# First half of the columns projected first in the opening, and a reordered finish of the last batch, in an attention and feed-forward kernel

**Profiler page.** The page is one execution under the profiler, slowest core; times in us unless marked ns, Lnnn a source line. Parts: engine busy times, 40 slices in busy tenths (PEclk is TensorE's granted clock), DMA queues, the critical chain, the costliest instruction groups (busy, mean ns, idle before and its releaser), DMA issues.

```text
span 1704.5 us, 24688 instructions
## 1 busy us (share of the span) xinstructions
PE 1683.5 (99%) x8608; PEld 1423.3 (84%) x8608; DVE 1186.8 (70%) x2026; ACT 1015.0 (60%) x1350; POOL 504.7 (30%) x563
## 2 busy tenths in 40 slices
PE   8999999999999999999999999999999999999998
PEld 6888888888888888888888887888888888888887
DVE  6888878888878888888887876455455454545454
ACT  5977877877877877877877776141413132323231
POOL 4544444544544544544544440000000000000000
PEclk9999999999999999999999999999999999999999
DMA  5556555555545555545556654300000000000000
GB/s 156 136 126 160 134 130 147 136 131 144 136 127 147 136 132 143 137 129 145 137 131 167 145 132 132 148 13 25 1 25 1 25 1 26 1 25 1 25 1 25
DMA packets 76700, 162.75 MB, mean 95 GB/s; under 512 B 28256, under 2 KB 28640, under 8 KB 76576
## 3 DMA queue, kind: packets, MB, share of 16 engines
q1 hardware_dynamic: 67216, 127.98, 30.5%
q10 hardware_dynamic: 8352, 29.50, 5.3%
q0 software_dynamic: 1008, 3.67, 0.5%
HBM read 68.97 MB, written 20.19 MB: 52 GB/s over the span
## 4 chain that ended last, share of the span: by engine, by line
PE 92%; issue 2%; POOL 2%; DMA 1%; ACT 1%; DVE 1%; SPq 0%; POOLq 0%; ACTq 0%; DVEq 0%
PE bank L1158 19%; PE bank L1083 14%; PE pair L1236 14%; PE pair L1235 14%; PE pair L1140 6%; PE pair L1139 6%; PE bank L1172 5%; PE pair L1225 3%; PE pair L1226 3%; PE bank L1114 3%; PE bank L1252 2%; PE bank L1253 2%; DMA Dp<-work 1%; POOL rs L425 1%; PE bank L1075 1%
## 5 line engine op out<-in xcount | busy, mean ns | idle before, releaser
L1236 PE MATMUL pair<-hl,f 128*128 128x512 f32 x1024 | 398.4, 389 | 0.0
L1235 PE MATMUL pair<-hh,f 128*128 128x512 f32 x1024 | 398.4, 389 | 0.0
L572 ACT ACTIVATE P<-pair,sh 128x1024 f32<-128x1024 f32 x256 | 286.1, 1117 | 144.6 <-PE pair L1140 137.3
L798 DVE TENSOR_TENSOR Pl<-P,Ph 128x1024 fp32r<-128x1024 f32 x256 | 316.0, 1235 | 73.0 <-ACT Ph L577 71.2
L1158 PE MATMUL bank<-Ph,V 128*128 128x512 f32 x1024 | 362.8, 395 | 4.0 <-ACT work L583 2.4
L623 ACT ACTIVATE hr<-pair,ct 128x512 f32<-128x512 f32 x128 | 88.3, 690 | 360.1 <-PE pair L1236 360.1
L1083 PE MATMUL bank<-w,xh 128*128 128x512 f32 (+1 forms) x1016 | 281.2, 339 | 1.3 <-DVE qk L769 1.2
L577 ACT ACTIVATE Ph<-P 128x1024 fp32r<-128x1024 f32 x256 | 271.7, 1061 | 8.1
L1158 PEld LDWEIGHTS bank<-Ph,V 128*128 128x128 f32 x1024 | 192.4, 188 | 51.3 <-issue 3.1
L425 POOL TENSOR_TENSOR rs<-ss,half 128x8 f32<-128x8 f32 x124 | 231.4, 1866 | 10.4
L1235 PEld LDWEIGHTS pair<-hh,f 128*128 128x128 f32 x1024 | 192.2, 188 | 40.0 <-issue 0.2
(11 more groups left out here) (126 smaller groups left out, 2731.7 us busy)
## 6 DMA issues: line engine op xcount, KB each, us to landing
stack<-turned SPq DMA_DIRECT2D x127, 384.0 KB, 5.9
stack<-turned SPq DMA_DIRECT2D x127, 256.0 KB, 5.7
work<-rows SPq DMA_DIRECT2D x128, 128.0 KB, 3.0
raw<-in_h ACTq DMA_DIRECT2D x16, 512.0 KB, 6.2
xr<-in_h ACTq DMA_DIRECT2D x16, 512.0 KB, 5.0
f<-raw ACTq DMA_DIRECT2D x12, 512.0 KB, 5.5
f<-raw SPq DMA_DIRECT2D x10, 512.0 KB, 9.2
xr<-in_x SPq DMA_DIRECT2D x8, 512.0 KB, 9.0
```

The source lines that it names most:

```text
L572: e.activation(M.P[:, i % 2, :], M.SB[i % 2][:, :], ACT.Exp, bias=M.sh[:, h:h + 1]).then_inc(S["exp"])
L798: e.tensor_tensor(M.Pl[:, u % 4, :], M.P[:, u % 2, :], M.Ph[:, u % 4, :].bitcast(f32), ALU.subtract).then_inc(S["pl"])
L1235: e.matmul(ps, w, M.hh[src][:, k, :].bitcast(to), start=k == 0, stop=False)
L1236: d = e.matmul(ps, w, M.hl[src][:, k, :].bitcast(to), start=False, stop=k == KH - 1)
```

**Old kernel.**

| what | value |
|---|---|
| time, median of 3 runs | 1706.24 us (1705.73 to 1706.93) |
| the profiled execution's own time | 1706.31 us |
| its span | 1704.5 us |
| TensorE busy | 1683.5 us, 99% |
| VectorE busy | 1186.8 us, 70% |
| ScalarE busy | 1015.0 us, 60% |
| GpSimd busy | 504.7 us, 30% |
| TensorE busy in 12.60 to 27.00 us | 12.51 of 14.40 us |
| TensorE busy in 60 to 400 us | 339.33 of 340.00 us |
| TensorE busy in 1690.00 to 1704.50 us | 8.01 of 14.50 us |

**Reference program.**

```python
def _layernorm(x, axis=-1, eps=1e-05):
    m = jnp.mean(x, axis=axis, keepdims=True)
    v = jnp.var(x, axis=axis, keepdims=True)
    return (x - m) / jnp.sqrt(v + eps)

# x (8, 512, 256) float32; 16 heads of 64; all weights float32
def attention(x, w_q, w_kv, w_out, b_out, scale):
    q = heads(x @ w_q)                      # (8, 16, 512, 64)
    k, v = map(heads, jnp.split(x @ w_kv, 2, axis=-1))
    q = q / jnp.maximum(jnp.linalg.norm(q, axis=-1, keepdims=True), 1e-12) * jnp.exp(scale)
    k = k / jnp.maximum(jnp.linalg.norm(k, axis=-1, keepdims=True), 1e-12)
    attn = jax.nn.softmax(jnp.einsum('bhid,bhjd->bhij', q, k), axis=-1)
    return merge(jnp.einsum('bhij,bhjd->bhid', attn, v)) @ w_out + b_out

def feed_forward(x):                        # ternary weights, hidden width 1024
    h = silu((x @ w1.T) * s1) * ((x @ w2.T) * s2)
    h = gelu((h @ h1.T) * t1)               # exact gelu
    h = gelu((h @ h2.T) * t2)
    return (h @ w3.T) * s3

x = x + _layernorm(attention(_layernorm(x)))
x = x + _layernorm(feed_forward(_layernorm(x)))
```

**Modification.** In the opening the columns of the first pair of heads (256 of 512) are projected, squared, summed and clamped for all four tiles before those of the second pair. The low halves of the first two weight pieces are made in two parts, 256 columns and the other 512, and both stand behind the norm of the first batch; those of the third and fourth piece move behind the first pair's scaling of tiles 1 and 3. Each pair has its own clamp on GpSimd, over 8 columns of sums in place of one over 16.

In the last batch TensorE does the last hidden block's product of tile 0 after two blocks of tile 1. VectorE takes the mean off tiles 1 to 3 before their root is there, and one instruction then multiplies by the root and adds the residual. Tile 0 is normalised and added on GpSimd. The output is stored in three transfers (tiles 0 and 1, tile 2, tile 3) in place of two. Other batches' last products keep their order.

```diff
@@ -389,8 +389,9 @@
         load_xv(b)
-    for t0, t1 in ((0, NT - 1), (NT - 1, NT)):
-        q.wait_ge("x2", NT * (B - 1) + t1)
+    for t0, t1 in ((0, 2), (2, 3), (3, 4)):
+        q.wait_ge("x2p", 1)
+        q.wait_ge("x2", NT * (B - 1) + t1 - 1)
         e.dma_start(M.out[B - 1][:, t0:t1, :], M.xv[:, (B - 1) % 2, t0:t1, :]).then_inc(S["last"], 16)
@@ -431,10 +432,9 @@
         ss, rs = M.ss[:, u:u + 2, own], M.rs[:, u:u + 2, own]
-        if pair == 0:
-            q.wait_ge("ssum", u + 2)
-            e.tensor_scalar_max(M.ss[:, u:u + 2, :], M.ss[:, u:u + 2, :], TINY).then_inc(S["smax"], 2)
-        q.wait_ge("smax", u + 2)
+        q.wait_ge("ssum" if pair else "ssuma", u + 2)
+        e.tensor_scalar_max(ss, ss, TINY).then_inc(S["smax" if pair else "smaxa"], 2)
+        q.wait_ge("smax" if pair else "smaxa", u + 2)
         e.tensor_tensor(rs, ss, M.half[:, 0:8].rearrange("p (a b) -> p a b", a=2), ALU.pow
@@ -473,6 +473,18 @@
+    def first_norm():
+        q.wait_ge("rd4", B)
+        e.tensor_scalar(M.yf[:, 0, :], M.yf[:, 0, :], M.mv2[:, 0, 0:1], M.rd2[:, 0:1], ALU.subtract, ALU.mult
+                        ).then_inc(S["yn4p"])
+    def first_add():
+        x = M.xv[:, (B - 1) % 2, 0, :]
+        q.wait_ge(f"x1{(B - 1) % 2}", 16 * ((B - 1) // 2 + 1))
+        q.wait_ge("yn4p", 1)
+        e.tensor_tensor(x, x, M.yf[:, 0, :], ALU.add).then_inc(S["x2p"])
@@ -516,9 +528,13 @@
         last_root(t)
+        if t == 0:
+            first_norm()
+        elif t == 1:
+            first_add()
     q.wait_ge(f"store{B % 2}", 16 * (B // 2))
     q.wait_ge(f"store{(B - 1) % 2}", 16 * (B // 2 - 1))
-    q.wait_ge("last", 32)
+    q.wait_ge("last", 48)
@@ -550,6 +566,16 @@
+    def first_square(u, pair):
+        half, cols = slice(256 * (u % 2), 256 * (u % 2) + 256), slice(256 * pair, 256 * pair + 256)
+        q.wait_ge("qk" if pair else "qka", u + 1)
+        if u < 2:
+            q.wait_ge("ssuma", (u + 3) * pair)
+        else:
+            q.wait_ge("ssum" if pair else "ssuma", u - 1)
+        e.activation(M.sq[:, half], qk_bank(M, u)[:, cols], ACT.Square).then_inc(S["sq" if pair else "sqa"])
@@ -633,11 +659,11 @@
     x_high(0, 1)
-    square(0)
-    square(1)
+    for t in range(NT):
+        first_square(t, 0)
     split_w(2)
-    square(2)
-    square(3)
+    for t in range(NT):
+        first_square(t, 1)
     split_w(3)
@@ -750,6 +776,13 @@
+    def first_split(n, rest):
+        cols = slice(256, 768) if rest else slice(0, 256)
+        q.wait_ge("wh", WPOS[n])
+        e.tensor_tensor(M.wl[:, 0, n, cols], M.stage[n][:, cols], M.wh[:, 0, n, cols].bitcast(f32),
+                        ALU.subtract).then_inc(S["wl" if rest else "wla"])
@@ -759,6 +792,13 @@
+    def first_sums(u, pair):
+        half, own = slice(256 * (u % 2), 256 * (u % 2) + 256), slice(4 * pair, 4 * pair + 4)
+        q.wait_ge("sq" if pair else "sqa", u + 1)
+        e.reduce_sum(M.ss[:, u, own], M.sq[:, half].rearrange("p (h d) -> p h d", d=DH), AX.X
+                     ).then_inc(S["ssum" if pair else "ssuma"])
@@ -774,6 +814,7 @@
         q.wait_ge("rq" if pair else "rqa", t + 1)
+        q.wait_ge("sq", t + 1)
         e.tensor_tensor(M.qk[:, 0, t, cols].rearrange("p (h d) -> p h d", d=DH),
@@ -935,25 +976,43 @@
+    def last_centre(t):
+        q.wait_ge("ln4b", NT * (B - 1) + t + 1)
+        e.tensor_scalar(M.yf[:, t, :], M.yf[:, t, :], M.mv2[:, t, 0:1], 1.0, ALU.subtract, ALU.mult
+                        ).then_inc(S["yn4"])
+    def last_add(t):
+        x = M.xv[:, (B - 1) % 2, t, :]
+        q.wait_ge(f"x1{(B - 1) % 2}", 16 * ((B - 1) // 2 + 1))
+        q.wait_ge("yn4", NT * (B - 1) + t)
+        q.wait_ge("rd4", B + t)
+        e.scalar_tensor_tensor(out=x, in0=M.yf[:, t, :], scalar=M.rd2[:, t:t + 1], in1=x, op0=ALU.mult, op1=ALU.add
+                               ).then_inc(S["x2"])
...
         ln1(0, t)
-    split_w(0)
     for t in range(NT):
         ln1b(0, t)
-    split_w(1)
+    first_split(0, 0)
+    first_split(1, 0)
     x_low(0, 0)
     x_low(0, 1)
+    first_split(0, 1)
+    first_sums(0, 0)
+    first_split(1, 1)
+    first_sums(1, 0)
     scales()
-    head_sums(0)
-    head_sums(1)
-    split_w(2)
-    head_sums(2)
-    head_sums(3)
+    first_sums(2, 0)
+    first_sums(3, 0)
+    for t in range(NT):
+        first_sums(t, 1)
     first_scale(0, 0)
     first_scale(1, 0)
-    split_w(3)
+    split_w(2)
     first_scale(2, 0)
     first_scale(3, 0)
+    split_w(3)
     v_low(0)
@@ -1049,11 +1108,14 @@
             x3_low(b + 1)
-    finish4(B - 1, 0)
-    for t in range(1, NT):
+    for t in range(NT):
         finish4(B - 1, t)
-        finish4b(B - 1, t - 1)
-    finish4b(B - 1, NT - 1)
+        if t == 2:
+            last_add(1)
+        if t:
+            last_centre(t)
+    last_add(2)
+    last_add(3)
@@ -1074,6 +1136,13 @@
+    def project_half(t, k, c0, c1, ps):
+        xs = slice(t * 128, (t + 1) * 128)
+        for n, (l, r) in enumerate(((M.xh, M.wh), (M.xl, M.wh), (M.xh, M.wl))):
+            d = e.matmul(ps, l[:, k, xs], r[:, 0, k, c0:c1], start=k == 0 and n == 0, stop=k == 1 and n == 2,
+                         skip_group_check=True)
+        return d
@@ -1086,13 +1155,31 @@
         b, qd, t = u // (4 * NT), u // NT % 4, u % NT
-        if u >= NT - 1:
+        if u >= NT:
             wait_bank(q, ("qk", u))
...
         q.wait_ge("wl", WQ[qd])
-        project(t, qd, 0, 512, qk_bank(M, u)).then_inc(S["qk"])
+        if u < NT:
+            q.wait_ge("sqa", u + 1)
+        c0 = 0 if u >= NT else 256
+        project(t, qd, c0, 512, qk_bank(M, u)[:, c0:512]).then_inc(S["qk"])
+    def first_tiles(u):
+        for t in (u, u + 1):
+            if t == NT - 1:
+                wait_bank(q, ("qk", t))
+        for k in range(2):
+            q.wait_ge("xh", k + 1)
+            q.wait_ge("xl", k + 1)
+            q.wait_ge("wh", WPOS[k])
+            q.wait_ge("wla", k + 1)
+            for t in (u, u + 1):
+                d = project_half(t, k, 0, 256, qk_bank(M, t)[:, 0:256])
+                if k:
+                    d.then_inc(S["qka"])
@@ -1237,21 +1324,23 @@
         src, to = b % 2, kind(rounded)
-        for t in range(NT):
-            ts = slice(t * 128, (t + 1) * 128)
-            ps = last_bank(M, b, t)
-            for k in range(KH):
-                q.wait_ge("hl", hcount(b, 2, k))
-                if t == 0 and k == 0:
-                    q.wait_ge("yb", 2 * NQ)
-                    q.wait_ge("ev", NG)
-                    q.wait_ge("wy", NT * b)
-                q.wait_ge(f"f{F5 + k // 4}", 16)
-                w = M.f5[:, k, :].bitcast(to)
-                e.matmul(ps, M.hh[src][:, k, ts].bitcast(to), w, start=k == 0, stop=False)
-                d = e.matmul(ps, M.hl[src][:, k, ts].bitcast(to), w, start=False, stop=k == KH - 1)
-            d.then_inc(S["w3"])
+        order = [(t, k) for t in range(NT) for k in range(KH)]
+        if b == B - 1:
+            order.insert(KH + 1, order.pop(KH - 1))
+        q.wait_ge("yb", 2 * NQ)
+        q.wait_ge("ev", NG)
+        q.wait_ge("wy", NT * b)
+        for t, k in order:
+            ts, ps = slice(t * 128, (t + 1) * 128), last_bank(M, b, t)
+            q.wait_ge("hl", hcount(b, 2, k))
+            q.wait_ge(f"f{F5 + k // 4}", 16)
+            w = M.f5[:, k, :].bitcast(to)
+            e.matmul(ps, M.hh[src][:, k, ts].bitcast(to), w, start=k == 0, stop=False)
+            d = e.matmul(ps, M.hl[src][:, k, ts].bitcast(to), w, start=False, stop=k == KH - 1)
+            if k == KH - 1:
+                d.then_inc(S["w3"])
@@ -1296,6 +1385,8 @@
     turn_idle(6)
+    first_tiles(0)
+    first_tiles(2)
     for t in range(NT):
```

**Forecast.** TensorE, 99% busy, bounds the long middle; chains of small steps set the opening and tail. 1706.2 less 1.9 and 1.1 gives about 1703.2, put at 1703.0 us as the delayed split may cost less; range 1701.6 to 1704.6.

**Effect.** New time over old: 0.9973, so close to no change.

| | before | after |
|---|---|---|
| median, 13 runs each | 1706.24 us (1704.94 to 1708.73) | 1702.56 us (1700.86 to 1704.83) |
| profiled execution, span | 1704.5 us | 1703.0 us |
| profiled execution, own time | 1706.31 us | 1704.83 us |

The ratio after to before is 0.9973, 95% interval 0.9966 to 0.9980. The medians differ by 3.68 us (0.22%), inside that interval. The profiled execution of the changed kernel was the slowest of its 13, 2.3 us above their median, so its span understates the change; where those 2.3 us lie is part of the reading.

What follows compares the result with a forecast made beforehand.

Steps and rivals of the forecast that it cites:

- 1.9 us from the opening: Opening: the low half of the turned keys moves from 24.70 to about 22.8, 1.9 us earlier.
- 1.1 from the tail: Tail: the last store starts 1.1 us earlier, after 1.3 us off the last add and 0.2 given back.
- What a chain loses there should come through whole: Opening and tail: single chains of small steps set the time, so time cut there shortens the kernel in full.
- The norm freed of the split ahead of it: Opening: without the 0.96 us weight split ahead, the first batch's norm, transposes and x splits start about 1.0 us earlier.
- The first sums at GpSimd: Opening: with half the columns first, two tiles' sums reach GpSimd near 14.8 instead of 17.35, about 2.5 us earlier.
- GpSimd's clamp, power and scale keep their lengths: Opening: these steps take as long as before, so scaling of tiles 2 and 3 moves from 22.90 to about 20.4.
- The fourth weight split ahead of the turned keys: Opening: this 0.96 us VectorE split now precedes the turned keys' low half and gives back some gain, 0.6 us.
- The tail, forecast 1.3 us less at the last add: Tail: filling TensorE's gap and moving a scale and an add off VectorE bring the last add 1.3 us forward.
- The four matmuls in TensorE's gap: Before the last hidden block's product: four 256-column matmuls of tile 1 fill TensorE's wait, worth 0.48 us.
- tile 0's scale and add, moved to GpSimd: Tail: one scale (0.41 us) and one add of about that length leave VectorE for GpSimd.
- The last root was to hide behind a centre and an add: Tail: the last tile's root, 0.64 us, runs hidden behind a centre and an add.
- The third store gives back 0.2 us: End of tail: the extra store takes some 0.6 us to issue, half of 1.19, before the last, costing 0.2 us.

**Why the prediction was right, and which of its terms were off.**

The forecast was 1703.0 us, 1.9 us from the opening and 1.1 from the tail, against 1706.24. Measured: 1702.56 us, ratio 0.9973 (0.9966 to 0.9980). The direction and the two places were right. The opening is the main cause, worth more than forecast; the tail came out near its sum by luck, through two errors that cancel.

**Main cause: the opening, some 3 us of lead that is kept.** With the opening changed alone the kernel took 1703.58 us against 1707.23 (ratio 0.9980, 0.9971 to 0.9988), its first exponential started at 24.68 in place of 27.80, and the last gelu, over 1660 us later, still came 2.69 us ahead. The forecast was 1.9 us. With the tail changed alone the kernel took 1706.12 us (ratio 0.9994, 0.9984 to 1.0004).

**The rows that the forecast was worked out from came from one execution, and a late one.** The kernel with the tail changed alone has the old opening's program, and its trace shows the clamp at 16.47 and the scaling of tiles 2 and 3 at 22.04, where the trace before has 17.35 and 22.90. In the trace before the first weight piece reached ScalarE's split 0.27 us later (6.61 against 6.34), and the 14 transposes of TensorE behind the norm took 3.79 us (2.30 and 1.49) in place of 2.56 (1.74 and 0.82), at a granted clock of 1.00 in both; no edit explains that, and its cause is not shown. So the leads up to the first sums are given against both.

**"What a chain loses there should come through whole" held on average, and not in each execution.** The changed kernel's profiled run brought only 0.43 of its 2.92 us to the last gelu. About 1.5 us went where TensorE's granted clock was down for some 3.5 us near 1037 us, in a part of the program that the change leaves alone. Over eight traces that unchanged middle took 1660.11 to 1664.82 us. The change is seen in medians, and at fixed points of the traces.

**The norm freed of the split ahead of it, forecast 1.0 us, "and the transposes and x splits with it": right for the norm, open for what follows.** The norm starts at 7.36 in place of 8.36 (8.09 with the tail alone). With only the norm put ahead of the two whole splits the first exponential came 0.96 us earlier than in the trace before, but against the trace of the tail alone the x splits ended 0.08 us earlier (11.73 against 11.81), and so did the scaling of tiles 2 and 3 start. By itself this step brought between 0.1 and 1.0 us. The two whole splits then stood between the norm and the x splits instead, and VectorE worked without a wait from 7.42 to 11.73; the change puts only their first 256 columns there.

**The first sums at GpSimd, forecast 2.5 us earlier, at 14.8: mis-sized, 3.48 against the trace before and 2.60 against the other.** With the opening alone changed GpSimd's first step there, the clamp of the sums, started at 13.87, where the old opening had it at 17.35 and at 16.47. TensorE's first projection came at 10.59 (12.59 before, 11.91 with the tail alone), because the norm was earlier and because the new order asks only for the first half of x, and its low half was just done, where the old one waited for both (the second took 0.69 us). From there to the clamp the halved steps saved another 1.3 to 1.5 us (3.28 in place of 4.56 or 4.76).

**"GpSimd's clamp, power and scale keep their lengths": failed, for 0.36 us.** From the clamp's start to the scaling of tiles 2 and 3 it was 5.55 us before and 5.19 with the new opening. In the old order the clamp lay beside a VectorE weight split (17.22 to 18.18, and the clamp ran from 17.35 to 18.29, 0.94 us); now it takes 0.27. With that split alone moved in the old kernel, the clamp took 0.26, and the power step beside the next split took 2.49 in place of 1.67. The Trainium skill, "SBUF — State Buffer", section "Who interferes with whom", states that a VectorE instruction with two SBUF inputs contends with a GpSimd instruction that reads SBUF. The traces agree: the clamp beside such a split took 0.94 us and ended 0.11 us after it. One step doesn't fit, and there the measurement decides: in the trace before, a power step that began 0.19 us ahead of such a split kept its 1.67 us and the split its 0.95. In the changed kernel the new neighbour is GpSimd's scale, 0.69 us in place of 0.35 for its two instructions beside the third weight split, which gives half of the clamp's gain back.

**The fourth weight split ahead of the turned keys, forecast cost 0.6 us: about right, 0.72 in two pieces.** With the opening alone changed, against the trace before, the scaling led by 3.84 us, the low half of the turned keys by 3.44 (21.26 in place of 24.70) and the first exponential by 3.12. The last 0.32 go because the values' low half stands behind the split as well and TensorE's next projection waited 0.81 us for it, ahead of the scores.

**The tail, forecast 1.3 us less at the last add: measured 0.98.** The tail is counted from the start of the last hidden block's low half to the end of the last add, 10.08 us before and 9.10 after. The four matmuls in TensorE's gap were worth 0.49 us (without them the tail took 9.59 us, with them 9.10), against 0.48 forecast. The failed step is the other term: that tile 0's scale and add, moved to GpSimd, gain their own length, 0.8 us. With tile 0 back on VectorE the tail took 9.24 us, 0.14 more, because VectorE then used up its waits: in the changed kernel it stood idle 0.15 us before tile 1 and 0.37 before tile 2, for TensorE's products. What is left, some 0.35 us, fits the centre taken ahead of the root and the scale joined with the add at 0.48 us, though no run has that alone: from the last tile's variance step to the end of the last add it was 1.78 us before (1699.61 to 1701.39) and 1.41 after (1698.57 to 1699.98). The last root was to hide behind a centre and an add, and did but for 0.1 us: it ended at 1699.40 and the last scale and add ran from 1699.50. It was hidden before too (it ended at 1700.48, and the scale behind it started at 1700.52), so this brought nothing.

**The third store gives back 0.2 us: failed, it gives back nothing that shows.** The forecast halved a row of 1.19 us for two stores, but that is the time from the first issue's start to the second's end, with a wait for data in it; one issue takes 0.33 us. The last store was issued at about 1700.0, within 0.03 us of the last add's end. 1.3 less 0.2 is 1.1, and 0.98 less nothing is 0.98: the sum hid both misses.

**What stays open.** The medians say 3.7 us and the ratio 4.6, the traces 3.9 to 4.1 at the two ends against the trace before, and against the other trace of the old opening 2.98 us up to the scaling of tiles 2 and 3. The old opening leaves TensorE idle for 1.8 us before the turned keys, the new one for 0.8 at most. After that gap TensorE's granted clock fell to 0.50 in two of four traces with the old order of columns (with the tail alone changed, and, after 2.31 us of idle time, with VectorE's third weight split moved in the old kernel) and in none of four with the new one. From the scaling of tiles 2 and 3 to the first exponential it was 6.06 and 6.28 us with a fall, 4.90 and 4.88 without. That would add to what the change is worth on average, but four traces of each don't settle it, nor how often TensorE's early transposes are as slow as in the trace before.

**What to carry to other kernels.**

Where an opening is a chain over several engines, ask of each step for the smallest part of its input that lets the next one start: the norm let through, half the columns and half of x brought the first GpSimd step 2.6 to 3.5 us forward, and letting the norm through without cutting the splits 0.1 to 1.0. Before a forecast is worked out from one trace of an opening, take a second: two executions of the same opening differed by 0.86 us here. Before work is moved off an engine in a tail, look at what that engine waits for: here moving 0.8 us of VectorE's work gained 0.14 us, and filling 0.48 us of TensorE's gap 0.49. A merged row of several issues is a stretch and not a sum; take the time of one from the view by tile.

**What the runs showed of the hardware.**

- In the opening GpSimd's short steps grew where a VectorE weight split (two inputs from SBUF, 0.95 us) started just ahead of or at the same time as them: a clamp from 0.26 to 0.94 us, two scalings from 0.35 to 0.69, a power step from 1.67 to 2.49. But a split that began 0.19 us after the start of the power step (21.11 against 20.92, in the trace before) left it at 1.67 us, and the split at 0.95. Against a start only 0.02 us ahead (20.23 against 20.25, with the third weight split moved in the old kernel) the split won and kept its 0.95 us.
- TensorE's clock at one and the same place differs between executions. After an idle gap of 1.8 us in the opening the granted clock stayed at 1.00 in the traces of the kernel before and of the one with the norm first, and was at 0.50, the lower of its two levels (1.2 GHz), in that of the tail alone. The six transposes after the gap took 1.66 us in place of 1.09. The Trainium skill, "TensorE: Matmul & The Clock Gate", part 1, says that the gate depends on how busy the engine has been and knows only a half and a full rate; the 0.50 and 1.00 agree.
